# Attention over 4096 pixels: raw projection tiles held in SBUF until the scales are known, and chunk 0 in three passes over q

## The edit

Every tile but k0, q0, q1, k5, k6 and k7 is copied unscaled from PSUM to SBUF as soon as it is made (q and k into the spent parts of `x_stage`), and scaled from there later; ScalarE takes the scale from a register. One bound serves q, k and v in place of three. Products of q7, v7, k3 and k4 stand between the first maxima. Chunk 0 has three passes over q, of 8, 12 and 12 tiles. The maxima of its later passes and of chunk 1 are spread evenly over them. The constant rows of `q_hi` come by a DMA instead of a GpSimd memset, GpSimd's part of x's low half waits for VectorE's, and other small orders move. The core of the diff:

```diff
-    FIRST_QB = 2
-    PASSES = [(0, 0, KT * FIRST_QB), (0, KT * FIRST_QB, QT)] + [(c, 0, QT) for c in range(1, CHUNKS)]
+    FIRST_QBS = (0, 2, 5, CHUNKS)
+    FIRST = len(FIRST_QBS) - 1
+    PASSES = [(0, KT * a, KT * b) for a, b in zip(FIRST_QBS, FIRST_QBS[1:])] + [(c, 0, QT) for c in range(1, CHUNKS)]
...
+    RAW = [(name[0], int(name[1:])) for name in "v0 v1 q2 v2 q3 v3 q4 v4 q5 v5 k1 k2 q6 v6 q7 v7 k3 k4".split()]
+    RAW_BANK = "m0 m1 a0 m0 a1 m1 a0 m0 a1 m1 a0 a1 a0 a1 a0 a1 a0 a1".split()
...
-    for i in range(KT - 1):
-        due = BASE[2] - BASE[1] - EARLY_MAXES
-        MAX_AT[0][2 * i] = [(1, EARLY_MAXES + n) for n in range(i * due // (KT - 1), (i + 1) * due // (KT - 1))]
-    pairs = (BASE[2] - BASE[1]) // 2 - AHEAD
-    for i in range(pairs):
-        MAX_AT[1][2 * i] = [(2, n) for n in range(i * MAXES // pairs, (i + 1) * MAXES // pairs)]
+    early = [(p, n) for p in range(1, FIRST) for n in range(BASE[p + 1] - BASE[p])] + [(FIRST, n) for n in range(MAXES)]
+    early = early[EARLY_MAXES:]
+    early_pairs = [(p, r) for p in range(FIRST) for r in range(0, BASE[p + 1] - BASE[p], 2)][:-AHEAD]
+    for i, (p, r) in enumerate(early_pairs):
+        MAX_AT[p][r] = early[i * len(early) // len(early_pairs):(i + 1) * len(early) // len(early_pairs)]
...
             for j in range(CHUNKS):
                 pool.wait_ge(x_hi_done, 2 * j + 1)
-                if j == 0:
-                    pool.wait_ge(x_ones_set, 1)
+                if j >= 1:
+                    pool.wait_ge(xb_lo_done, j + 1)
...
-            make_tile("v", 0)
-            make_tile("k", 0)
...
-            make_tile("v", 6)
-            turn_stats()
-            make_tile("q", 3)
-            spread_stats()
-            make_tile("v", 7)
+            for kind, i in (("k", 0), ("q", 0), ("v", 0), ("q", 1), ("v", 1), ("q", 2), ("v", 2), ("q", 3), ("v", 3),
+                            ("q", 4), ("v", 4), ("q", 5), ("v", 5), ("k", 1)):
+                make_tile(kind, i)
+            turn_stats()
+            make_tile("k", 2)
+            spread_stats()
+            make_tile("q", 6)
+            make_tile("v", 6)
             max_product(0, 0)
             max_product(0, 1)
+            make_tile("q", 7, 0, 2)
+            max_product(0, 2)
+            make_tile("q", 7, 2, 4)
+            max_product(0, 3)
+            make_tile("q", 7, 4, 5)
             turn_v(0)
...
+            def raw_to_sbuf(kind, i):
+                act.wait_ge(raw_made, RAW.index((kind, i)) + 1)
...
+                nc.scalar.activation(raw(kind, i), tile_bank(kind, i)[0:L, :], ACT.Copy).then_inc(raw_out, 1)
+
+            def raw_hi(kind, i):
+                act.wait_ge(raw_out, RAW.index((kind, i)) + 1)
+                dst = q_hi[0:L, cols(i)] if kind == "q" else k_hi[0:L, max_cols(i + FIRST - 1)]
+                nc.scalar.activation(dst, raw(kind, i), ACT.Copy, scale=half_scale).then_inc(tile_hi_done, 1)
+
+            def raw_copy(kind, i):
+                act.wait_ge(tile_hi_done, QK.index((kind, i)) + 1)
+                nc.scalar.activation(raw(kind, i), raw(kind, i), ACT.Copy, scale=half_scale).then_inc(tile_copied, 1)
...
             tile_hi("k", 0)
             tile_hi("q", 0)
+            raw_to_sbuf("q", 6)
             tile_hi("q", 1)
-            tile_hi("q", 2)
+            raw_to_sbuf("v", 6)
+            raw_hi("q", 2)
+            raw_hi("q", 3)
             turned_v_hi(0)
-            for i in range(3, 6):
-                tile_hi("q", i)
+            raw_to_sbuf("q", 7)
+            raw_hi("q", 4)
+            raw_to_sbuf("v", 7)
+            for i in range(2, 5):
+                raw_copy("q", i)
+            raw_to_sbuf("k", 3)
+            raw_to_sbuf("k", 4)
             turned_v_hi(1)
-            tile_hi("q", 6)
-            tile_hi("q", 7)
-            tile_hi("k", 1)
```

More of the change, by code:

```diff
@@ L78, in attention_conv_kernel @@
     FROM_PSUM = 3
[L79 to L89, removed]
+    RAW = [(name[0], int(name[1:])) for name in "v0 v1 q2 v2 q3 v3 q4 v4 q5 v5 k1 k2 q6 v6 q7 v7 k3 k4".split()]
+    RAW_BANK = "m0 m1 a0 m0 a1 m1 a0 m0 a1 m1 a0 a1 a0 a1 a0 a1 a0 a1".split()
+    TILES_MADE = [(name[0], int(name[1:])) for name in "k0 q0 q1 k5 k6 k7".split()]
+    TILE_BANK = {"k0": "s0", "q0": "s1", "q1": "s2"}
+    BY_BANK = [[u for u, name in enumerate(RAW_BANK) if name == of] for of in ("m0", "m1", "a0", "a1")]
+    RAW_HEIR = {u: users[n - 1] for users in BY_BANK for n, u in enumerate(users) if n}
+    Y_USES = [(name[0], int(name[1:])) for name in "v0 v1 v2 v3 v4 v5 v6 v7 f0 k5 k6 k7".split()]
+    Y_AT = {(0, 2): ("v", 2), (0, 6): ("v", 3),
+            (1, 1): ("v", 4), (1, 5): ("v", 5), (1, 9): ("v", 6),
+            (2, 1): ("v", 7),
+            (3, 6): ("k", 5), (3, 11): ("k", 6), (3, 16): ("k", 7)}
+    FACTOR_AT = (2, 3)
+    WD_AT = (2, 6)
+    RAW_HI_AT = {(0, 0): ("q", 5), (0, 2): ("q", 6), (0, 4): ("q", 7), (0, 6): ("k", 1), (2, 3): ("k", 2),
+                 (2, 8): ("k", 3), (3, 2): ("k", 4)}
+    RAW_COPY_AT = {(1, 0): ("q", 5), (1, 2): ("q", 6), (1, 4): ("q", 7), (1, 7): ("k", 1), (2, 4): ("k", 2),
+                   (2, 9): ("k", 3), (3, 3): ("k", 4)}
     EARLY_MAXES = 4
@@ L155, in attention_conv_kernel @@
         stat_max = sb("stat_max", [P, 1])
[L156 to L160, removed]
+        stat_diag = sb("stat_diag", [P, 3])
+        stat_all = sb("stat_all", [P, 3])
+        bound = sb("bound", [P, 1])
+        inverse_bound = sb("inverse_bound", [P, 1])
+        to_half = sb("to_half", [P, 1])
+        v_to_half = sb("v_to_half", [P, 1])
         v_power = sb("v_power", [P, 1])
@@ L275, in attention_conv_kernel @@
         HALVES_KNOWN = 7
-        S_SCALE_KNOWN = 8
-        V_POWER_KNOWN = 9
+        V_HALVES_KNOWN = 8
+        S_SCALE_KNOWN = 9
+        V_POWER_KNOWN = 10
         def half_cols(a):
@@ L293, in max_cols, with raw @@
         def max_cols(p):
-            return cols(0 if p <= 1 else p)
+            return cols(0 if p < FIRST else p)
+        def raw(kind, i):
+            if kind == "v":
+                return v_all[:, cols(i)]
+            return x_stage[0:L, i - 2, 0, :] if kind == "q" else x_stage[0:L, i - 1, 1, :]
         def tile_bank(kind, i):
             name = f"{kind}{i}"
+            if (kind, i) in RAW:
+                return by_name[RAW_BANK[RAW.index((kind, i))]]
             return by_name[TILE_BANK[name]] if name in TILE_BANK else y_bank
@@ L361, in _ @@
                     sp.dma_start(ident[:, :], identity).then_inc(ident_in, 16)
+                if j == 4:
+                    sp.wait_ge(row_const_set, 1)
+                    rows = q_hi[L:LS, :].rearrange("r (j n) -> r j n", n=CHUNK)
+                    sp.dma_start(rows, row_const[:, :].unsqueeze(1).broadcast_to([2, CHUNKS, CHUNK]))\
+                        .then_inc(q_rows_in, 16)
             sp.dma_start(wd_in[:, :], wd).then_inc(wd_landed, 16)
             sp.wait_ge(tile_hi_done, 1)
-            sp.dma_start(k_hi[0:L, pass_cols(1)], k_hi[0:L, pass_cols(0)]).then_inc(keys_again, 16)
+            for p in range(1, FIRST):
+                sp.dma_start(k_hi[0:L, pass_cols(p)], k_hi[0:L, pass_cols(0)]).then_inc(keys_again, 16)
             move_max_rows(0)
             load_x_res(0)
-            move_max_rows(1)
+            for p in range(1, FIRST):
+                move_max_rows(p)
             for c in range(CHUNKS):
                 if c + 1 < CHUNKS:
-                    move_max_rows(c + 2)
+                    move_max_rows(c + FIRST)
                 if c >= 1:
@@ L427, in pool_lo @@
                                         ALU.subtract).then_inc(pool_lo_done, 1)
[L429 to L454, removed]
@@ L455, in _, with first_parts @@
-            copied_v_lo(CHUNKS - 1)
+            def first_parts(p):
+                for half in range(2):
+                    pool.wait_ge(acc_out[half], p + 1)
+                nc.gpsimd.tensor_tensor(acc_first[:, p, :, 0:L], acc_first[:, p, :, 0:L], acc_first[:, p, :, L + 1:V2],
+                                        ALU.add).then_inc(first_joined, 1)
+            copied_v_lo(0)
+            pool.wait_ge(max_rows_done, 2)
+            for i in range(2, 5):
+                copy_lo("q", i)
@@ new lines, in _ @@
+            copied_v_lo(1)
+            for g in range(4):
+                pool_lo(g)
+            copied_v_lo(2)
+            for g in range(4, 8):
+                pool_lo(g)
+            copied_v_lo(3)
+            first_parts(0)
+            copy_lo("q", 5)
+            copied_v_lo(4)
+            copy_lo("q", 6)
+            copy_lo("q", 7)
+            copied_v_lo(5)
+            copy_lo("k", 1)
+            copied_v_lo(6)
+            pool.wait_ge(wd_landed, 16)
+            pool.wait_ge(scale_step, V_POWER_KNOWN)
@@ new lines, in _ @@
+            nc.gpsimd.tensor_tensor(wd_in[0:L, :], wd_in[0:L, :], v_power[0:L, :].broadcast_to([L, C]), ALU.mult)\
+                .then_inc(wd_scaled, 1)
+            first_parts(1)
+            copied_v_lo(7)
+            copy_lo("k", 2)
```

(136 more changed lines are left out.)

238 lines of the change are left out of this document (94 added, 144 removed).

## The program it belongs to

```python
# x: (8, 192, 64, 64); LATENT = 96; N = 64 * 64 = 4096
t = jnp.einsum('bchw,oc->bohw', x, Wt) + bt[None, :, None, None]   # Wt: (288, 192)
Q, V, K = t[:, :96], t[:, 96:192], t[:, 192:]                      # each (B, 96, N) after reshape
score = jnp.einsum('bcq,bck->bqk', Qf, Kf) / 96 ** 0.5             # 4096 x 4096 per image
index = jax.nn.softmax(score, axis=1)                              # over q, for every key
out = jnp.einsum('bcq,bqk->bck', Vf, index)
out = jnp.einsum('bchw,oc->bohw', out, Wd) + bd[None, :, None, None]
return out + x
```

## Baseline

| | before |
|---|---|
| time, median of 3 | 436.17 us (435.92 to 437.1) |
| the profiled execution: time, span | 435.96 us, 434.3 us |
| busy share PE, DVE, ACT, POOL | 95%, 85%, 73%, 15% |
| chain that ended last | PE 82%, DVE 8%, issue 4%, DMA 2% |
| mean granted TensorE clock, cores 0 to 7 | 0.985 to 0.996 |

### One profiled run, no edit

How to read it: one execution, slowest core, us unless ns; L and a number is a source line. 1 busy time by engine, 2 the same in 40 slices (tenths; PEclk the granted TensorE clock), 3 DMA queues, 4 the chain that set the end, 5 groups by cost and what they waited for, 6 DMA issues and landing times.

```text
span 434.3 us, 10474 instructions; the slowest of 8 cores (432.5 to 434.3 us)
## 1 busy us (share of the span) xinstructions
PE 410.5 (95%) x3324; PEld 268.6 (62%) x3324; DVE 368.6 (85%) x626; ACT 317.0 (73%) x608; POOL 64.9 (15%) x66
## 2 busy tenths in 40 slices
PE   3778898999999999999999999999999999999995
PEld 1444355665666666666666666666666666666664
DVE  4986786998888999899988998899889998976655
ACT  4738657787887677776877687767777777778893
POOL 5555664112310000000100010001000000000000
PEclk9896999999999999999999999999999999999999
DMA  7700100000000020001100020001000200011201
GB/s 189 240 3 9 37 2 2 2 0 2 2 2 2 0 62 15 2 2 37 38 2 2 20 57 0 2 20 57 2 2 0 76 2 2 2 38 39 72 2 38
DMA packets 9314, 11.75 MB, mean 27 GB/s; under 512 B 3340, under 2 KB 4334, under 8 KB 9262
## 3 DMA queue, kind: packets, MB, share of 16 engines
q1 hardware_dynamic: 9074, 10.89, 9.1%
q10 hardware_dynamic: 188, 0.19, 0.2%
HBM read 7.81 MB, written 3.15 MB: 25 GB/s over the span
## 4 chain that ended last, share of the span: by engine, by line
PE 82%; DVE 8%; issue 4%; DMA 2%; ACT 1%; SPq 1%; DVEq 0%; ACTq 0%
PE acc_bank L615 28%; PE s_bank L590 12%; PE s_bank L578 12%; PE m_bank L496 12%; PE s_bank L579 12%; DVE part_max L906 4%; DVE x_part_max L928 2%; DMA x_stage<-x_parts 2%; PE y_bank L663 1%; PE y_bank L665 1%; PE y_bank L664 1%; PE y_bank L651 1%; DVE p_lo L1025 1%; DVE x_lo L952 1%; DMA k_hi<-max_rows 0%
## 5 line engine op out<-in xcount | busy, mean ns | idle before, releaser
L815 ACT ACTIVATE p_hi<-s_bank 128x512 f16<-128x512 f32 x255 | 151.5, 594 | 87.3 <-PE s_bank L590 87.0
L1025 DVE TENSOR_TENSOR p_lo<-s_bank,p_hi 128x512 f16<-128x512 f32 x247 | 169.3, 685 | 36.8 <-ACT s_bank L823 35.4
L906 DVE TENSOR_REDUCE part_max<-m_bank 128x1 f32<-128x512 f32 x256 | 172.9, 680 | 13.6 <-PE m_bank L496 12.7
L823 ACT ACTIVATE s_bank<-s_bank 128x512 f32<-128x512 f32 x247 | 147.4, 597 | 0.0
L615 PE MATMUL acc_bank<-v_ops,p_hi 128*128 128x193 f16 x1024 | 145.7, 246 | 0.0
L615 PE MATMUL acc_bank<-v_ops,p_lo 128*128 128x97 f16 x1024 | 139.9, 207 | 0.2 <-DVE p_lo L1025 0.2
L615 PEld LDWEIGHTS acc_bank<-v_ops,p_lo 128*128 128x128 f16 x1024 | 98.8, 97 | 16.1 <-issue 4.8
L615 PEld LDWEIGHTS acc_bank<-v_ops,p_hi 128*128 128x128 f16 x1024 | 100.0, 98 | 13.0 <-issue 0.7
L496 PE MATMUL m_bank<-q_hi,k_hi 96*128 96x512 f16 x256 | 97.9, 385 | 5.3 <-DVE part_max L906 2.8
L590 PE MATMUL s_bank<-k_hi,q_hi 98*128 98x512 f16 x255 | 97.0, 380 | 1.3 <-DMA k_hi<-max_rows 1.3
L578 PE MATMUL s_bank<-k_lo,q_hi 96*128 96x512 f16 x255 | 96.7, 379 | 0.0
(11 more groups left out here) (161 smaller groups left out, 270.2 us busy)
## 6 DMA issues: line engine op xcount, KB each, us to landing
x_stage<-x_parts SPq DMA_DIRECT2D x16, 256.0 KB, 7.4
y_sb<-x SPq DMA_DIRECT2D x8, 384.0 KB, 3.6
y<-y_sb SPq DMA_DIRECT2D x14, 192.0 KB, 2.1
y<-y_sb SPq DMA_DIRECT2D x4, 96.0 KB, 1.9
k_hi<-max_rows SPq DMA_DIRECT2D x18, 1.0 KB, 2.0
w_in<-w_parts ACTq DMA_DIRECT2D x1, 144.0 KB, 3.0
w_in<-w_parts SPq DMA_DIRECT2D x1, 144.0 KB, 3.1
k_hi<-k_hi SPq DMA_DIRECT2D x1, 96.0 KB, 2.1
```

The lines of the kernel that those rows point to most:

```text
L815: nc.scalar.activation(p_hi[:, g % P_RING, :], s, ACT.Exp, bias=P_SHIFT, scale=exp_scale)
L823: nc.scalar.activation(full, s, ACT.Exp, bias=P_SHIFT, scale=exp_scale).then_inc(p_done, 1)
L906: nc.vector.tensor_reduce(part_max[:, kt, qb:qb + 1], m_bank[number % M_RING][:, :], axis=AX.X, op=ALU.max).then_inc(max_taken, 1)
L1025: nc.vector.tensor_tensor(p_lo[:, g % P_RING, :], s_bank[g % S_RING][:, :], p_hi[:, g % P_RING, :], ALU.subtract).then_inc(p_lo_done, 1)
```

## Forecast, written ahead of the run

VectorE was taken to bound the kernel until about 100 us, then TensorE. Chunk 0 would end at 46 + 51.8 + 3 + 4 = 105 us, 4 us before 109; predicted 431.3 us, range 426.5 to 436.

## Measured

Run time went down by 1.1%.

The changed kernel takes 431.5 us (431.4 and 431.64) against 436.05 us, ratio 0.9892 (95% interval 0.9863 to 0.9922): 4.7 us faster by the ratio. Some executions of the kernels here, of this one those of 459.17 and 497.2 us, were disturbed, with the cores of one die at a lower clock and the other die's near 430 us, and all times given leave them out.

What follows compares the result with a forecast made beforehand.

Steps and rivals of the forecast that it cites:

- the main one: Chunk 0: 52 maxima spread evenly over three passes, none waiting for a block of 20; end 4 us before 109.
- 51.8 + 3 + 4: Chunk 0 from 46 us: VectorE's 52 maxima and 24 low halves, extra join, split and eviction, first-pass idle time.
- The 109 us: Chunk 0's end before the change: first complete score at 69.24 us, then VectorE owes 38.2 us.
- until about 100 us this kernel is filled by VectorE: Prologue and chunk 0: VectorE fills the kernel until about 100 us, TensorE after that.
- 1 to 2 us earlier: Prologue: the first row of maxima comes 1 to 2 us earlier, the first pass starts near 46 us.
- The 4 us of idle time: Chunk 0's first pass: VectorE idles 4 us while GpSimd makes low halves and ScalarE has raw tiles to scale.
- 3 us for one more join: Chunk 0: the extra join, split and eviction cost VectorE 3 us, by estimate.
- After chunk 0 nothing changes: Later chunks: what chunk 0 wins is won at the end; the earlier scales may add a microsecond.
- The feared stall: Chunk 0's first two passes: fixed orders stall exponentials, TensorE starves, kernel takes 438 us; slower by over 0.3%: 0.09.
- just under VectorE: Chunk 0: ScalarE owes 32 x 1.19 us plus some 18 us from 44 us, ending near 100 us.

Runs made afterwards that it cites:

- the filled kernel: The kernel before with 24 extra products of x and the weights in the prologue, into free banks, which nothing reads: 434.96 us, ratio 0.9983.

## Looking back

### Why the time was predicted right and its source wrong

The forecast was 431.3 us and the kernel takes 431.5. The sum had the right total from wrong parts, and that they met within 0.2 us is luck. The step that failed is the one that was called the main one: that spreading 52 maxima (reductions on VectorE) evenly over three passes of chunk 0 would save the time in which VectorE idles behind a block of 20. The main cause of the gain is the new prologue. The parts compare so:

| | forecast | measured |
|---|---|---|
| end of chunk 0 before | 109 us | 110.9 us (median) |
| first pass starts, with the change | 46 us | 43.5 us (first exponential, median) |
| from there to chunk 0's end | 51.8 + 3 + 4 = 58.8 us | 61.4 us on four cores, 63.0 us on four |
| end of chunk 0, with the change | 105 us | 105.7 us (median) |
| chunks after chunk 0 | no change | 1.2 us longer |

The 109 us were also more than their own sum, 69.24 + 38.2 = 107.4 us.

**The cause is the new prologue.** With chunk 0 back in two passes and 20 maxima behind its first eight tiles, and all the rest of the change kept, the kernel takes 429.0 us against 435.89, so the prologue, with the small orders that came with it, is worth 6.9 us. Of these, 4.3 us are there when ScalarE starts its first exponential (43.3 against 47.6 us, medians of the cores). From there chunk 0 takes 59.7 us with two passes, where it took 63.3 us in the kernel before with the same two passes. TensorE was busy 59.66 us of that stretch before and 55.75 us after (core 0), since the products of three k tiles are now made in the prologue and those of a fourth in chunk 1; VectorE's work there shrank by only 0.6 us. About 1.2 us go back in chunk 1.

**Chunk 0 was not filled by VectorE alone.** The forecast began with "until about 100 us this kernel is filled by VectorE" and worked out chunk 0 by VectorE's work. But TensorE was busier in each of the four stretches of 10 us from 30 to 70 us (7.55, 8.28, 8.93 and 8.36 us against VectorE's 5.65, 7.22, 7.93 and 5.21), and over chunk 0, with 59.66 against 53.29 us of 63.3. Work on either engine counts. Four reductions more, 2.7 us of VectorE, made the kernel with two passes 1.7 us slower; five products of one k tile more, 1.17 us of TensorE, made chunk 0 of the kernel with three passes 1.2 us longer.

**The first row of maxima was mis-sized.** The first pass cannot score before the first eight maxima are reduced and their row is moved. This row was put 1 to 2 us earlier and came 3.8 us earlier (39.3 against 43.1 us). 0.5 us of it are earlier statistics, 3.2 us a shorter way from them to the row (10.5 against 13.7 us, medians). Three things in that way have a number. TensorE's granted clock was 0.57, a mean between 1.2 and 2.4 GHz, at 34 to 40 us in the kernel before, core 0, after it had been busy 2.83 of the 6 us ahead, and a product of 512 columns took 0.43 us at 37 us and 0.23 us at 39.5 us; with extra products in those gaps the clock stayed at 1.00 and the way took 12.1 us, 1.5 us less. The changed kernel is busy there with raw tiles, 10.00 and 9.86 us of the two stretches from 10 to 30 us (core 1), and held 1.00 up to 50 us. Whole tiles instead of cut ones between the maxima make the way 1.0 us longer. And in the kernel before q0's low half (0.7 us) stood ahead of the row, and the first instruction of the row's split into two f16 rows took 0.79 us, now 0.17, as GpSimd waits for the row before it makes its low halves; this part was not tried by itself. A fall of the clock to 1.2 GHz under gaps is what the Trainium skill describes in "TensorE: Matmul & The Clock Gate", section "HAM oscillation — how this bites in real kernels"; the filled kernel, whose clock stayed at 1.00, agrees.

**Spreading the maxima lost time.** With the three passes kept and the maxima put where two passes had them, the kernel takes 428.68 us against 431.5: the spread costs 2.8 us, and the third pass nothing that shows. The forecast saw idle VectorE time ahead of 70 us and meant to fill it by easing the crowd there. Spread, the first pass, in which GpSimd makes the low halves, takes 17.1 us instead of 21.2, and the other 24 tiles, in which VectorE is all but full, 44.3 instead of 38.5 us. VectorE's idle time in chunk 0 came out the same either way (5.57 and 5.55 us, core 0), so the evening out saved none of it. The 4 us of idle time that the forecast left in the first pass were real (17.10 - 13.45 = 3.65 us), but 1.92 us in the later passes were left out. What the new order added is busy time: it put the split of a row of maxima beside GpSimd's work, 1.35 us more than in the crowded kernel over both splits, out of 1.68 us more work of VectorE, and chunk 0 is 1.7 us longer on a core whose clock held. Behind that slow split TensorE waits 1.8 us for VectorE, and on four cores the clock is then at 1.2 GHz for some 3 us (0.72 as the mean of 52 to 58 us), and chunk 0 takes 1.6 us more on those. No run moved the split alone, so that it is the cause of both is read from the traces and not tested. If more work of VectorE costs here what the four extra reductions cost (1.7 us for 2.7), 1.68 us of it would make 1.1 us by estimate, and the rest of the 1.7 us has another source, which stays open.

**The third pass's own work was put too high.** The forecast added 3 us for one more join (the reduction of a row's partial maxima), split and eviction (copy of the sums out of PSUM). With crowded maxima VectorE's work in chunk 0 is 54.15 us with three passes and 52.67 with two, so 1.5 us (core 0), and it costs no time: VectorE idles 5.55 instead of 7.1 us. TensorE's wait of 1.3 us for the second pass's row of maxima, there in both kernels with two passes (core 0), is gone with three.

**"After chunk 0 nothing changes" was wrong.** The three k tiles that stay for later now all stand in chunk 1, one more than before, and the chunks after chunk 0 take 1.2 us longer. Put back into chunk 0, the products cost the same 1.2 us there, and the kernel stays at 431.52 us.

The feared stall behind ScalarE's and GpSimd's fixed orders did not come: ScalarE waits 14.9 us for scores in chunk 0, 14.8 us before (core 0). Nor is ScalarE just under VectorE, as the forecast had it with some 56 us of work from 44 us on: it is busy 47.1 us there, VectorE 55.8.

### What to carry to other kernels

A sum over one engine's work needs the other engines' busy time of the same stretch beside it: here TensorE was the busier one, and what shortened chunk 0 was work taken off TensorE. Evening out an engine's work over a stretch saves nothing by itself; look at whether its idle time falls, and at what its small instructions now stand beside. Test the halves of a change apart, since a right total can hide a part that loses. In a prologue that waits for a global value, products whose results can be parked keep TensorE's clock up and clear the way for what comes after the value.

### What the runs showed of the hardware

- Instructions of VectorE on 128x4 elements that take 0.16 to 0.17 us took 0.64 to 0.99 us beside a GpSimd tensor-tensor: `TENSOR_SCALAR` 0.83 us (50.80 to 51.63, GpSimd's instruction ending at 51.60) and `SCALAR_TENSOR_TENSOR` with two SBUF inputs 0.99 us, while a reduction with one input kept 0.17. In the kernel before, on core 0, a `TENSOR_SCALAR` of 128x7 took 1.69 us, from 28.53 to 30.22, while GpSimd's memset of `q_hi` ran from 26.68 to 30.19; on the other cores, where the memset was over or ending when it began, it took 0.23. The Trainium skill has this in "SBUF — State Buffer", section "Who interferes with whom": the two engines share one pair of ports, held for a whole instruction, and reductions on trn2 don't take it. The ends of these instructions agree with it.
- The same gap of 1.8 us in TensorE's work was followed by a clock of 0.50 (1.2 GHz) on some cores and by none lower than 1.00 on others. In the changed kernel the cores that had their statistics by 28.6 us (1, 2, 3 and 5) had the stretch at a mean clock of 0.72 at 52 to 58 us, those at 29.1 us or later had not; with whole tiles between the first maxima it was the cores with their statistics at 28.1 us or later that had it (0.72 to 0.85), and those by 27.9 us had not. What is seen to differ between these cores is a start some tenths of a us earlier or later. All eight cores of the changed kernel end within 1.0 us (428.8 to 429.8).
